# The inner sum of a two-stage adapter and expert kernel as [inner, token], with the first weight as stationary fp32 operand loaded for every pair

**Trace summary.** The page is one execution under the profiler, slowest core; times in us unless marked ns, Lnnn a source line. Parts: engine busy times, 40 slices in busy tenths (PEclk is TensorE's granted clock), DMA queues, the critical chain, the costliest instruction groups (busy, mean ns, idle before and its releaser), DMA issues.

```text
span 320.6 us, 9498 instructions
## 1 busy us (share of the span) xinstructions
PE 293.3 (91%) x2008; PEld 268.8 (84%) x2009; DVE 256.7 (80%) x953; ACT 227.4 (71%) x692; POOL 75.6 (24%) x100
## 2 busy tenths in 40 slices
PE   0637999999999999999999999999999999999980
PEld 0425899999999999999999999999999999999880
DVE  2578678887988798878888888888888888888965
ACT  2162877777777777777777777777777777777650
POOL 2105240515053314331433234232510000000000
PEclk9999999999999999999999999999999999999996
DMA  4958997799879989997999799969994222200001
GB/s 145 258 144 288 329 247 166 253 362 229 195 270 348 265 178 308 355 231 160 301 359 240 156 355 323 231 158 365 334 219 111 73 71 59 57 16 17 18 16 33
DMA packets 44573, 66.07 MB, mean 206 GB/s; under 512 B 5712, under 2 KB 36176, under 8 KB 42768
## 3 DMA queue, kind: packets, MB, share of 16 engines
q0 software_dynamic: 16320, 48.24, 55.6%
q1 hardware_dynamic: 27872, 17.37, 22.8%
q10 hardware_dynamic: 368, 0.33, 0.4%
HBM read 46.51 MB, written 4.72 MB: 160 GB/s over the span
## 4 chain that ended last, share of the span: by engine, by line
PE 88%; DVE 5%; DMA 4%; issue 1%; SPq 1%; ACT 0%; DVEq 0%
PE ps_wo L912 11%; PE ps_wo L907 11%; PE ps_wo L908 10%; PE ps_wi L882 10%; PE ps_wi L883 10%; PE ps_wi L887 10%; PE ps_ht L924 10%; PE ps_l L968 5%; PE ps_yt L959 3%; PE ps_l L988 3%; DMA xt_sb<-in_x_t 2%; DMA sort_sb<-in_sort_c 1%; PE ps_wo L952 1%; PE ps_wo L953 1%; PE ps_wo L935 1%
## 5 line engine op out<-in xcount | busy, mean ns | idle before, releaser
L539 ACT ACTIVATE ps_ht<-ps_ht,small_sb 128x128 f32<-128x128 f32 x288 | 80.2, 345 | 2.1 <-PE ps_ht L924 1.2
L907 PE MATMUL ps_wo<-wo_sb,ht_hi 128*128 x288 | 73.0, 286 | 0.0
L908 PE MATMUL ps_wo<-wo_sb,ht_hi 128*128 x288 | 72.5, 283 | 0.0
L882 PE MATMUL ps_wi<-wi_sb,yt_hi 128*128 x144 | 63.1, 438 | 0.0
L883 PE MATMUL ps_wi<-wi_sb,yt_hi 128*128 x144 | 57.2, 397 | 0.0
L907 PEld LDWEIGHTS ps_wo<-wo_sb,ht_hi 128*128 128x128 f32 x288 | 54.9, 191 | 2.1 <-issue 0.3
L908 PEld LDWEIGHTS ps_wo<-wo_sb,ht_hi 128*128 128x128 f32 x288 | 54.9, 191 | 0.0
L725 DVE TENSOR_TENSOR ht_lo<-ps_ht,ht_hi 128x512 fp32r<-128x512 f32 x72 | 49.4, 686 | 4.7 <-ACT ht_hi L546 1.4
L524 ACT ACTIVATE yt_hi<-ps_yt 128x256 fp32r<-128x256 f32 x36 | 13.9, 385 | 55.2 <-PE ps_yt L959 55.2
L912 PE MATMUL ps_wo<-wo_sb,ht_lo 128*128 x288 | 46.9, 285 | 0.0
L887 PE MATMUL ps_wi<-wi_sb,yt_lo 128*128 x144 | 44.7, 391 | 0.0
(11 more groups left out here) (140 smaller groups left out, 498.8 us busy)
## 6 DMA issues: line engine op xcount, KB each, us to landing
wi_raw<-in_wi POOLq DMA_DIRECT2D x8, 1024.0 KB, 5.8
wo_raw<-in_wo POOLq DMA_DIRECT2D x8, 1024.0 KB, 9.0
wi_sb<-in_wi POOLq DMA_DIRECT2D x7, 1024.0 KB, 10.9
wo_sb<-in_wo POOLq DMA_DIRECT2D x7, 1024.0 KB, 14.6
wi_sb<-wi_raw POOLq DMA_DIRECT2D x7, 1024.0 KB, 9.0
wo_sb<-wo_raw POOLq DMA_DIRECT2D x7, 1024.0 KB, 9.5
xt_sb<-in_x_t SPq DMA_DIRECT2D x72, 64.0 KB, 5.9
x_sb<-in_x SPq DMA_DIRECT2D x72, 64.0 KB, 5.9
```

The lines of the kernel that those rows point to most:

```text
L539: last = nc.scalar.activation(ps_ht[:, n, cols], ps_ht[:, n, cols], ACT.Gelu, bias=bi_sb[:, ds(expert * NIC + (n * CPB + c), 1)])
L882: mm(o, yt_hi[:, rows], wi_sb[:, ds(at + (c * INNER + n * BANK), BANK)], start=(c == 0), stop=False)
L907: mm(o, ht_hi[:, c * P:c * P + P], wo_sb[:, ds(wo_at + c * D, D)], start=False, stop=False)
L908: mm(o, ht_hi[:, c * P:c * P + P], wo_sb[:, ds(wo_at + (WSZ + c * D), D)], start=False, stop=False)
```

**Old kernel.**

| what | before |
|---|---|
| median of 3 runs | 323.83 us |
| lowest and highest of the runs | 323.7 and 331.2 us |
| time of the profiled execution | 322.59 us |
| its span | 320.6 us |
| mean granted TensorE clock | 0.991 of full speed |
| PE busy | 293.3 us, 91% of the span |
| DVE busy | 256.7 us, 80% |
| ACT busy | 227.4 us, 71% |
| POOL busy | 75.6 us, 24% |
| moved by DMA | 66.07 MB, mean 206 GB/s |
| slices of the span with the most DMA traffic | 358 to 366 GB/s |

**Reference program.**

```python
# stage 0: 64 sequences, D=256, A=64, 16 domains
hidden = gelu(einsum('bsd,ad->bsa', x, down_W) + down_b)
expert_out = einsum('bsa,boa->bso', hidden, expert_W[idx]) + expert_b[idx]   # or hidden itself, where idx is not valid
hidden = expert_out + domain_emb[idx]
y = layernorm(einsum('bsa,da->bsd', hidden, up_W) + up_b + x) * ln_gamma + ln_beta
# stage 1: 8 experts, H=256, I=1024
h = gelu(einsum('bsh,bhi->bsi', y, Wi[e]) + bi[e])                            # exact gelu
o = einsum('bsi,bih->bsh', h, Wo[e]) + bo[e]
out = layernorm(o + y) * gamma[e] + beta[e]
```

**Modification.** The inner sum is now made as [inner, token]: for each of the 8 pieces of 128 inner features, two fp32 products with a 128x128 piece of the first weight as the stationary operand and 128 columns of the transposed y as the moving one. The transposes of h, its copy to SBUF, the split of y and the split of the first weight are gone. The first weight of a pair's expert is loaded, 1 MB, for each of the 36 pairs by SyncE's queue into a ring of four. The second weight is split as before and now held for four experts. The domain sum moves from step t to the next, the up sum from one step to two behind, the transpose of y and the inner sum from two to three behind; the outer sum stays four behind. The gelu works on quarters of the inner sum (two pieces in a bank of PSUM each).

```diff
-WRING = 3
+WRING = 4
+NQ = 4
+CPQ = NIC // NQ
...
-        wi_sb = sb("wi_sb", [P, WRING * 2 * WSZ], F32R)
+        wi_sb = sb("wi_sb", [P, RING, WSZ])
         wo_sb = sb("wo_sb", [P, WRING * 2 * WSZ], F32R)
-        wi_raw = sb("wi_raw", [P, WSZ])
         wo_raw = sb("wo_raw", [P, WSZ])
...
-        yt_hi = sb("yt_hi", [P, D], F32R)
-        yt_lo = sb("yt_lo", [P, D], F32R)
+        yt_sb = sb("yt_sb", [P, D])
         hot_sb = sb("hot_sb", [HOTK, P], F32R)
-        h_sb = sb("h_sb", [P, INNER])
...
-        ps_wi = psum("ps_wi", [P, NHALF, BANK])
-        ps_ht = psum("ps_ht", [P, NHALF, BANK])
+        ps_ht = psum("ps_ht", [P, NQ, BANK])
...
+            def load_wi(u, k):
+                code, = neighbours(sp, u * RING + (CODE + CODES_PAD + k), [NCODE - 1])
+                sp.dma_start(wi_rows(wi_sb[:, k, :]), wi_of(ds(code % NEXP, 1))).then_inc(s_wi_in[k], 16)
...
             load(0, 1)
+            sp.wait_ge(s_idx, 2)
+            load_wi(0, 0)
             load(0, 2)
+            load_wi(0, 1)
             load(0, 3)
-            sp.wait_ge(s_idx, 2)
+            load_wi(0, 2)
+            load_wi(0, 3)
...
-                if t is None or 1 <= t <= NPAIR - RING:
-                    wait(sp, s_x_used, u * RING + k)
-                    load(u + (k + RING - 1) // RING, (k - 1) % RING)
+                if t is None or 2 <= t <= NPAIR - RING + 1:
+                    wait(sp, s_x_used, u * RING + k - 1)
+                    load(u + (k + RING - 2) // RING, (k - 2) % RING)
+                if has(t, 0) and (t is None or t >= RING):
+                    wait(sp, s_x_used, u * RING + k - 1)
+                    load_wi(u, k)
...
+            def load_wo(e, r):
+                pool.dma_start(wo_rows(wo_raw[:]), wo_of(e)).then_inc(s_raw_wo, 16)
+                pool.dma_start(wo_rows(wo_place(r, 0)), wo_of(e)).then_inc(s_wo_hi, 16)
+            first = slice(0, 1)
             pool.wait_ge(s_sort_c, 16)
-            pool.dma_start(wi_rows(wi_raw[:]), wi_of(slice(0, 1))).then_inc(s_raw_wi, 16)
-            load_gb(slice(0, 1), 0)
-            pool.dma_start(wo_rows(wo_raw[:]), wo_of(slice(0, 1))).then_inc(s_raw_wo, 16)
-            pool.wait_ge(s_first_lo, 1)
-            tell(0, s_wi_split)
-            pool.wait_ge(s_first_lo, 2)
-            pool.wait_ge(s_gb, 32)
-            tell(1, s_wo_split)
+            load_gb(first, 0)
+            pool.wait_ge(s_xt[0], 32)
+            load_wo(first, 0)
...
             for r in range(1, NEXP):
                 e = ds(table(pool, r + EXPERT_AT, NEXP - 1), 1)
-                pool.dma_start(wi_rows(wi_raw[:]), wi_of(e)).then_inc(s_raw_wi, 16)
-                pool.dma_start(wo_rows(wo_raw[:]), wo_of(e)).then_inc(s_raw_wo, 16)
                 if r >= WRING:
                     pool.wait_ge(s_o, table(pool, r + PAIRS_END, NPAIR) + 1)
                     nc.gpsimd.tensor_tensor(waited_pool[:], zero[:], zero[:], ALU.add)
-                pool.dma_start(wi_rows(place(wi_sb, r, 0)), wi_of(e)).then_inc(s_wi_hi, 16)
-                pool.dma_start(wo_rows(place(wo_sb, r, 0)), wo_of(e)).then_inc(s_wo_hi, 16)
+                load_wo(e, r)
                 load_gb(e, r)
-                pool.wait_ge(s_wi_hi, 16 * r)
-                negate(wi_sb, r, 2 * r - 1)
-                pool.wait_ge(s_raw_wi, 16 * (r + 1))
-                pool.dma_start(place(wi_sb, r, 1), wi_raw[:], accum_op=ALU.add).then_inc(s_wi_sum, 16)
-                pool.wait_ge(s_wo_hi, 16 * r)
-                negate(wo_sb, r, 2 * r)
+                pool.wait_ge(s_wo_hi, 16 * (r + 1))
+                nc.gpsimd.tensor_scalar(wo_place(r, 1), wo_place(r, 0).bitcast(F32), -1.0, 1.0,
+                                        ALU.mult, ALU.mult).then_inc(s_negated, 1)
+                pool.wait_ge(s_negated, r)
                 pool.wait_ge(s_raw_wo, 16 * (r + 1))
-                pool.dma_start(place(wo_sb, r, 1), wo_raw[:], accum_op=ALU.add).then_inc(s_wo_sum, 16)
-                pool.wait_ge(s_wi_sum, 16 * r)
-                tell(2 * r, s_wi_split)
+                pool.dma_start(wo_place(r, 1), wo_raw[:], accum_op=ALU.add).then_inc(s_wo_sum, 16)
                 pool.wait_ge(s_wo_sum, 16 * r)
                 pool.wait_ge(s_gb, 32 * (r + 1))
-                tell(2 * r + 1, s_wo_split)
+                tell(r, s_wo_split)
...
-            first_high(wi_raw, place(wi_sb, 0, 0), s_raw_wi)
-            first_high(wo_raw, place(wo_sb, 0, 0), s_raw_wo)
...
-                if has(t, 2):
-                    wait(act, s_yt, pair - 1)
-                    nc.scalar.activation(yt_hi[:], ps_yt[:, 0:D], ACT.Copy).then_inc(s_yhi, 1)
+                if has(t, 3):
+                    wait(act, s_yt, pair - 2)
+                    for c in range(NDC):
+                        nc.scalar.activation(yt_sb[:, c * P:c * P + P], ps_yt[:, c * P:c * P + P],
+                                             ACT.Copy).then_inc(s_yt_out, 1)
+                if has(t, 1):
+                    wait(act, s_exp, pair)
+                    nc.scalar.activation(z_parts[:], ps_l0[:, P:2 * P], ACT.Copy).then_inc(s_zhi, 1)
+                    nc.scalar.activation(z_rows[0:A, :], ps_l0[0:A, P:2 * P], ACT.Copy)
+                    nc.scalar.activation(z_rows[A:P, :].rearrange("d (s t) -> d s t", s=2),
+                                         dom_hot[A:P, ds((pair - 1) * 2, 2)].unsqueeze(2).to_broadcast([P - A, 2, SEQ]),
+                                         ACT.Copy).then_inc(s_z, 1)
+                if has(t, 3):
+                    wait(act, s_wo, pair - 2)
+                    nc.scalar.activation(hot_sb[:], exp_hot[:, ds(pair - 3, 1)].to_broadcast([HOTK, P]),
+                                         ACT.Copy).then_inc(s_hotc, 1)
+                def gelu(q):
+                    wait(act, s_inner, (pair - 3) * NQ + q + 1)
+                    for c in range(CPQ):
+                        cols = slice(c * P, c * P + P)
+                        last = nc.scalar.activation(ps_ht[:, q, cols], ps_ht[:, q, cols], ACT.Gelu,
+                                                    bias=bi_sb[:, ds(experts[k] * NIC + (q * CPQ + c), 1)])
+                    last.then_inc(s_h, 1)
+                def high(n):
+                    wait(act, s_h, (pair - 3) * NQ + 2 * n + 2)
+                    part = ht_hi[:, n * BANK:n * BANK + BANK].rearrange("p (q c) -> p q c", q=2)
+                    nc.scalar.activation(part, ps_ht[:, 2 * n:2 * n + 2, 0:CPQ * P], ACT.Copy).then_inc(s_hthi, 1)
+                if has(t, 3):
+                    for n in range(NHALF):
+                        gelu(2 * n)
+                        gelu(2 * n + 1)
+                        high(n)
...
                 if has(t, 0):
                     wait(act, s_down, pair + 1)
...
-                def evacuate(n):
-                    if has(t, 2):
-                        wait(act, s_wi, (pair - 2) * NHALF + n + 1)
-                        nc.scalar.activation(h_sb[:, n * BANK:n * BANK + BANK], ps_wi[:, n, :],
-                                             ACT.Copy).then_inc(s_inner, 1)
...
-            for n, (raw, tile) in enumerate(((wi_raw, wi_sb), (wo_raw, wo_sb))):
-                dve.wait_ge(s_first_hi, n + 1)
-                nc.vector.tensor_tensor(place(tile, 0, 1), raw[:], place(tile, 0, 0), ALU.subtract)\
-                    .then_inc(s_first_lo, 1)
...
+                        nc.vector.tensor_tensor(ht_lo[:, part].rearrange("p (q c) -> p q c", q=2),
+                                                ps_ht[:, 2 * n:2 * n + 2, 0:CPQ * P],
+                                                ht_hi[:, part].bitcast(F32).rearrange("p (q c) -> p q c", q=2),
                                                 ALU.subtract).then_inc(s_htlo, 1)
...
+                if t == 3:
+                    dve.wait_ge(s_raw_wo, 16)
+                    dve.wait_ge(s_wo_hi, 16)
+                    nc.vector.tensor_tensor(wo_place(0, 1), wo_raw[:], wo_place(0, 0), ALU.subtract)\
+                        .then_inc(s_first_lo, 1)
...
-                    wait(dve, s_yhi, pair - 1)
-                    nc.vector.tensor_tensor(yt_lo[:], ps_yt[:, 0:D], yt_hi[:], ALU.subtract).then_inc(s_ylo, 1)
...
-            def inner(pair, n, at):
-                o = ps_wi[:, n, :]
-                wait(pe, s_yhi, pair + 1)
-                for c in range(NDC):
-                    rows = slice(c * P, c * P + P)
-                    mm(o, yt_hi[:, rows], wi_sb[:, ds(at + (c * INNER + n * BANK), BANK)], start=(c == 0), stop=False)
-                    mm(o, yt_hi[:, rows], wi_sb[:, ds(at + (WSZ + c * INNER + n * BANK), BANK)], start=False, stop=False)
-                wait(pe, s_ylo, pair + 1)
-                for c in range(NDC):
-                    last = mm(o, yt_lo[:, c * P:c * P + P], wi_sb[:, ds(at + (c * INNER + n * BANK), BANK)], start=False,
-                              stop=(c == NDC - 1))
-                last.then_inc(s_wi, 1)
...
-                def inner_transposes():
```

(168 more changed lines are left out.)

49 lines of the change are left out of this document (10 added, 39 removed).

**Outcome.** Run time went up by 10.3%.

| | before | after |
|---|---|---|
| median | 324.04 us (323.39 to 331.2, 10 runs) | 360.59 us (354.21 to 364.17, 10 runs) |
| time of the profiled execution | 322.59 us | 356.52 us |
| its span | 320.6 us | 354.8 us |
| mean granted clock of TensorE | 0.991 | 0.986 |
| moved by DMA | 66.07 MB | 81.82 MB, mean 231 GB/s |

The kernel became slower: ratio 1.1027, 95% interval 1.0971 to 1.1083. Some executions of either kernel show a lower granted clock and take longer; the ratios here leave them out, and without them the median of the kernel after is 357.1 us and that of the kernel before 323.8 us.

The account below looks back on a forecast made before the run. TensorE was taken to bound the loop: 42.5 + 33 x 7.67 + 14 for the last two steps + 9 of tail gave 319 us of span, so about 322 us, 8 times in 10 between 314 and 333.

Parts of the forecast that it names:

- What bounds the loop: In the loop, TensorE bounds; about 15 MB more by DMA comes to some 270 GB/s, under the 360 reached.
- The trade of TensorE's work: In TensorE's step, 3.88 us of work becomes about 3.73, saving 0.15 us a step, 5 us over 33.
- The loop over VectorE: Between outer sums, VectorE needs about 6.5 us against TensorE's 7.2, so little waiting, but thin slack.
- the named risk: Closed loop from outer sum over VectorE or ScalarE to the next: at 8.1 us a step, about 337 us.
- The ends: First outer sum between 2 us earlier and 4 us later; about 3 us more in the drain.

**Why the prediction was wrong.**

The main cause of the slowdown is that the inputs of the adapter stage are loaded too late. With the new order of stages, the change issues the loads of a pair's transposed x, domain weights and x two steps ahead instead of three, in SyncE's program behind the stores that wait for the end of VectorE's step. With this alone done to the kernel before, the time rose from 324 to 351.7 us, 1.085 times (1.075 to 1.095), of the 1.103 of the whole change. In the changed kernel TensorE waits for the transposed x ten times inside its loop, 17.0 us in all, where the kernel before never does; these ten steps are 24 us longer than ten of the kernel before, of 30 us that the loop lost. With the loads moved ahead of the stores in the changed kernel these waits fell to 4.4 us and the time from 357.1 us to 342.0. No kernel with the new inner sum and three steps of lead was run.

Point by point:

- **What bounds the loop: wrong, and this is the step that failed.** The prediction took TensorE as the bound of the changed kernel and checked the transfers by bandwidth only, 270 GB/s against 360 reached. The bandwidth was there: with the same 81.8 MB the kernel ran in 329.3 us once the loads stood ahead of the stores, the first low part of h came earlier on VectorE and ScalarE issued the weight load. What was never costed is time: when a load can be issued, behind which wait, and how many steps of lead remain. The changed `load(... (k - 2) ...)` stood in the diff, and the terms could be read from the trace of the kernel before: VectorE's step ends 7.7 us after the outer sum, SyncE's register loads, stores and issue take some 3.5, the landing 5.9. That estimate is 17.1 us, and from an outer sum to the down sum two steps later are 16.1 us, three steps later 23.9.
- **SyncE's own program: not looked at.** In the changed kernel SyncE waits for the end of VectorE's step in 18 of its steps only; in the others it comes to its stores later, by its own program. With the loads ahead of the stores in the changed kernel SyncE's step, eight small transfers, the weight load and three register loads, took 7.4 to 7.9 us back to back and 8.4 in the mean, and held 38% of the chain. Issuing the weight load from ScalarE instead, in that kernel with the first low part of h also earlier on VectorE, took the time from 340.7 to 329.3 us. The Trainium skill, DMA: Bandwidth & Descriptors, section "Issuing engines are not separate DMA queues", states that issuing from several engines saves only the issuing sequencer's time, usually small beside the transfer. The trace agrees with both halves: with its register load the issue takes about 1.1 us of SyncE's time, beside 7.3 us from issue to landing. Yet moving it was worth 11 us of the kernel, as SyncE's program was the bound.
- **The trade of TensorE's work: right in kind, half the size.** The prediction set the new inner sum against the old one with its transposes and forecast a step 0.15 us shorter. The new inner sum, 32 passes of 128 columns, was forecast at 3.5 us, and it takes 3.50 (timeline of the kernel after):

```profile
236.71 0.39 PE L923 MATMUL ps_l<-g_sb,dw_sb 128*128 128x128 f32 x2
...
236.93 3.74 PE L874 MATMUL ps_ht<-yt_sb,wi_sb 128*128 128x128 f32 x32
...
240.43 0.36 PE L899 MATMUL ps_wo<-up_hi,z_parts 128*128 128x256 f32 x1
```

  From the domain sum to the up sum are 3.72 us, as forecast (3.73). But an undisturbed step, in the kernel with the loads ahead and the low part early, is 7.77 us in the mean of eight and not 7.67, against 7.83 us of eight of the kernel before: 0.06 us saved where 0.15 was forecast. Part of the rest is that the first product of the up sum, now right behind the inner sum, starts the next one 0.20 us later instead of 0.12.
- **The loop over VectorE: little waiting was forecast, and the named risk came, at 0.25 us a step.** In the last third of the changed kernel, where it does not wait for the transposed x, TensorE waits for the first low part of h and a step takes 8.02 us; with that part placed 0.7 us earlier it takes 7.77. The price that the prediction named for this route was 8.1 us a step and 337 us, which was near in the step, but it is at most some 8 us of the loss and isn't what made 357.
- **The ends: right.** The first outer sum starts 1.7 us later (forecast: 2 earlier to 4 later), and the last two steps take 3.5 us more (forecast: 3), of which the tail gives back 1.2.

A second cost hangs on two of the ten waits. In the changed kernel TensorE waited for the transposed x until 99.3 us; these are the windows around it (us; busy and count of PE, PEld, DVE, ACT, POOL; granted clock; DMA share; GB/s):

```profile
96.00:99.00 3.00, 1.05 (x9) 0.81 (x8) 1.26 (x4) 0.45 (x2) 0.00 (x0) 1.00 1.40 339
99.00:101.00 2.00, 1.67 (x8) 1.67 (x9) 0.00 (x0) 0.00 (x0) 0.00 (x0) 0.51 1.49 288
101.00:104.00 3.00, 3.00 (x22) 3.00 (x22) 2.27 (x9) 1.98 (x8) 1.37 (x1) 0.76 0.99 345
104.00:108.00 4.00, 4.00 (x36) 4.00 (x35) 3.24 (x12) 3.04 (x10) 1.43 (x2) 1.00 0.96 288
```

After a stretch in which TensorE was busy for 1.05 of 3 us the granted clock was 0.51, the lower of its two levels (1.2 GHz of 2.4), and from that down sum to the next outer sum the kernel took 6.05 us where 4.59 is usual: 1.5 us on top of the wait. The same came after the wait of 2.86 us that ended at 210.6 us (a granted clock of 0.50, and 6.21 us), and not after the one of 2.55 us that ended at 127.4 (1.00, and 4.58 us). The Trainium skill, TensorE: Matmul & The Clock Gate, section "What's actually happening", names these two levels for an idle and a busy engine; the trace agrees.

With all three moves made (loads ahead of the stores, low part early, weight load on ScalarE) 329.3 us are left against 323.7 of the kernel before: in the profiled executions the span is 7.5 us longer, of which the start is 3.2, one step with a wait for ScalarE's copy of the transposed y 2.4 and the last two steps 3.5, less 1.1 in the tail and 0.5 in the other steps. So none of the kernels run here with the new inner sum was faster than the kernel before; the nearest was 1.4% slower.

**What to carry to other kernels.**

When a change shifts a stage of a software pipeline, list for every transfer the event that releases its issue, its place in the issuing queue, its time to land, and the steps left until the consumer; bandwidth says nothing about that. An issuing queue is an engine with a program of its own: add up its instructions for a step, and put loads ahead of stores that wait for the end of the step. A gain on one engine can be real and invisible while another sets the step, as the 0.25 us here, so read it from a stretch where the other is calm.

**What the runs showed of the hardware.**

SyncE's instructions have no fixed price. A register load took 0.28 to 0.48 us undisturbed and up to 2.38, a 64 KB issue 0.33 to 0.55 and up to 1.73, and every kernel run here has such stretched ones, the kernel before too (up to 1.91 and 1.53). They come in bouts, and the bouts go with GpSimd's accumulating transfers, the 1 MB each that make the low part of the second weight. In the changed kernel with the loads ahead of the stores, 32 of SyncE's register loads and issues between 48 and 310 us took over 0.65 us. Of these, 31 lie between the issue of one of the seven accumulating transfers and the instruction of GpSimd that waits for its landing, stretches that hold 85 of the 363 such instructions; in the changed kernel itself it is 23 of 29. From 236 to 262 us, where GpSimd has no more transfers to issue, SyncE's took their short times in every step. No kernel without the accumulating transfers was run, so that they cause the stretching is argued and not shown.

The size of a transfer hardly mattered for its issue, 0.40 us for 1 MB against 0.33 to 0.55 for 64 KB, while the register load and the instructions around it brought the weight load to about 1.1 us of SyncE's time a step. Taking 31 MB of neighbours away brought the landing of the 64 KB transfers from 5.6 to 1.9 us, and the kernel gained only 1.4% by it.
